# Attention block of eight images: output weight folded into the values, quotient formed on the channel side

## The edit

- `w_vp` is applied to the normalised input, so that the values carry the output weight: the transposes of L767 and L774 become products, and the product of L875 goes. The kernel writes its output with channels on partitions; the host turns it back.
- The quotient is `attn_T` times `inv_all`, in the misc bank. The inverse denominators of each query must then lie along the columns: VectorE turns `inv_den` in four 32x32 pieces between the maxima, and SyncE stores them to DRAM and spreads them over 64 partitions each.
- The differences of neighbouring key blocks are taken of the raw input once (`x_steps`: VectorE for images 2 and 3 ahead of the first maxima, GpSimd for 4 to 7), and ScalarE scales them (`scale_steps`) in place of VectorE's L573.
- The residual is `xn` plus one bias column; the tiles that L562 and L567 made go.
- In the last image VectorE alone finishes from `attn`. GpSimd's and ScalarE's orders are rearranged.

```diff
-            def turn_values_by_rows(s, to):
+            def project_values_by_rows(s, to):
                 for tt in range(PAIRS):
                     for r in range(2):
                         rows = slice(r * C, (r + 1) * C)
-                        turned = nc.tensor.transpose(to[:, r * HALF + tt * C:r * HALF + (tt + 1) * C],
-                                                     keyed[s % 2][rows, tt * P:(tt + 1) * P], identity[rows, rows])
-                turned.then_inc(turned_made, 1)
+                        product = nc.tensor.matmul(to[:, r * HALF + tt * C:r * HALF + (tt + 1) * C],
+                                                   xn[s][rows, tt * P:(tt + 1) * P], w_vp[rows, rows], start=True, stop=True)
+                product.then_inc(values_made, 1)
...
-            def project_outcome(b):
-                pe.wait_ge(attn_copied, b + 1)
-                for tt in range(PAIRS):
-                    for cols in column_halves():
-                        queries = slice(tt * P + cols.start, tt * P + cols.stop)
-                        product = nc.tensor.matmul(misc[cols, tt * P:(tt + 1) * P], attn_T[b % 2][:, queries],
-                                                   w_vp[:, :], start=True, stop=True)
-                product.then_inc(y_made, 1)
...
             def divide(b):
-                dve.wait_ge(y_made, b + 1)
-                dve.wait_ge(inv_done, b + 1)
-                nc.vector.tensor_tensor(pixels(misc[:, :]), pixels(misc[:, :]),
-                                        inv_den[:, b, :].unsqueeze(2).to_broadcast([P, T, C]),
+                dve.wait_ge(var_eps_done, min(b + 5, BATCH))
+                dve.wait_ge(mean_done, min(b + 3, BATCH - 3))
+                dve.wait_ge(den_turned, b + 1)
+                dve.wait_ge(attn_copied, b + 1)
+                dve.wait_ge(inverse_spread[b % 2], 2 * DMA * (b // 2 + 1))
+                nc.vector.tensor_tensor(misc[:, :], attn_T[b % 2][:, :], inv_all[b % 2][:, :],
                                         ALU.mult).then_inc(y_mul_done, 1)
             def finish(b):
...
-                nc.vector.tensor_tensor(y_out[b % 2][:, :], misc[:, :], residual[b][:, :],
-                                        ALU.add).then_inc(y_done, 1)
+                nc.vector.scalar_tensor_tensor(y_out[b % 2][:, :], misc[:, :], bias_out[:, 0:1], xn[b][:, :],
+                                               ALU.add, ALU.add).then_inc(y_done, 1)
```

VectorE ahead of the first maxima, and its loop:

```diff
+            for z in (2, 3):
+                dve.wait_ge(xT_loaded[z], DMA)
+                nc.vector.tensor_tensor(x_steps[z - 2][:, :], x_T[z][:, 0:HALF - P], x_T[z][:, P:HALF],
+                                        ALU.subtract).then_inc(first_x_steps_done, 1)
             add_eps(1, wide[:, HALF + 3:HALF + 4])
...
             for b in range(1, LAST):
                 p, s, z = b + 1, b + 2, b + 3
                 reduce_chunk(p, 0, wide)
                 reduce_chunk(p, 1, wide)
+                if exists(z):
+                    copy_means(b)
+                if exists(s):
+                    add_eps(s, misc[:, VAR_COL])
                 if b >= 2:
                     divide(b - 2)
                     finish(b - 2)
                 reduce_chunk(p, 2, wide)
                 reduce_chunk(p, 3, wide)
+                turn_denominators(b - 1, misc)
                 reduce_chunk(p, 4, wide)
-                if exists(s):
-                    later_steps(s)
+                invert(b - 1)
+                turn_inverse(b - 1, (0,))
                 reduce_chunk(p, 5, wide)
-                turn_denominators(b - 1, misc)
+                turn_inverse(b - 1, (1, 2))
                 reduce_chunk(p, 6, wide)
```

GpSimd's loop:

```diff
             for b in range(1, LAST):
                 p, s = b + 1, b + 2
-                sum_probs(b - 1, T - 2)
+                if b > 1:
+                    sum_probs(b - 1, T - 3)
+                if b > 1:
+                    split_keys(p)
+                    sum_probs(b - 1, T - 2)
+                    sum_probs(b - 1, T - 1)
+                sum_probs(b, 1)
                 if exists(s):
                     rstd_of(s)
-                sum_probs(b - 1, T - 1)
-                for i in range(1, T - 2):
+                if b == 1:
+                    split_keys(p)
+                for i in range(2, T - 3):
                     sum_probs(b, i)
-                    if i == 3:
-                        split_keys(p)
```

ScalarE's loop:

```diff
             for b in range(1, LAST):
                 s, z = b + 2, b + 3
                 exp_tile(b, 0)
-                if exists(s):
-                    gain_of(s)
                 exp_tile(b, 1)
                 copy_attn(b - 1)
-                if exists(s):
-                    shift_of_image(s)
                 exp_tile(b, 2)
                 exp_tile(b, 3)
                 if exists(s):
+                    gain_of(s)
+                exp_tile(b, 4)
```

The end, on TensorE and on VectorE:

```diff
-            for h in range(2):
-                pe.wait_ge(attn_copied, b + 1 + h)
-                for k in range(2):
-                    tt = 2 * h + k
-                    product = nc.tensor.matmul(last_outcome(tt),
-                                               attn_T[b % 2][:, tt * P:(tt + 1) * P], w_vp[:, :], start=True,
-                                               stop=True)
-                    product.then_inc(last_y_made, 1)
...
+            nc.vector.transpose(last_den_T[:, :], wide[:, 0:HALF]).then_inc(den_turned, 1)
+            nc.vector.reciprocal(last_inv[:, :], last_den_T[:, 0:HALF:SQUARE]).then_inc(last_inv_done, 1)
+            nc.vector.transpose(inv_all[b % 2][:, :].rearrange("p (k i) -> p k i", i=SQUARE),
+                                last_inv[:, :].unsqueeze(2).to_broadcast([P, HALF // SQUARE, SQUARE])
+                                ).then_inc(last_inv_turned, 1)
             for h in range(2):
+                nc.vector.tensor_tensor(y_out[b % 2][:, half], attn[:, half], inv_all[b % 2][:, half],
+                                        ALU.mult).then_inc(last_mul_done, 1)
+                nc.vector.scalar_tensor_tensor(y_out[b % 2][:, half], y_out[b % 2][:, half], bias_out[:, 0:1],
+                                               xn[b][:, half], ALU.add, ALU.add).then_inc(last_y_done, 1)
```

More of the change, by code:

```diff
@@ L50, in attention_block @@
         minus_mean_of_group = packed[:, P:2 * P]
-        gamma_col, beta_col, bq_col, bk_col, bv_col = (packed[:, 2 * P + n:2 * P + n + 1] for n in range(COLUMNS))
+        gamma_col, beta_col, bq_col, bk_col, bv_col, bp_col = (packed[:, 2 * P + n:2 * P + n + 1] for n in range(COLUMNS))
         wq_turned = packed[0:C, CONSTS:CONSTS + P]
@@ L65, in attention_block @@
         key_shift = sb("key_shift", [P, 1])
[L66 to L69, removed]
+        bias_out = sb("bias_out", [P, 1])
         x_T = [sb(f"x_T{z}", [P, HALF]) for z in range(BATCH)]
         values = [sb(f"values{z}", [P, T * C]) for z in range(BATCH)]
-        residual = [sb(f"residual{z}", [P, T * C]) for z in range(BATCH)]
+        xn = [sb(f"xn{z}", [P, HALF]) for z in range(BATCH)]
+        x_steps = [sb(f"x_steps{z}", [P, HALF - P]) for z in range(2, BATCH)]
         sum_T = sb("sum_T", [P, BATCH])
@@ L82, in attention_block @@
         chunk_max = sb("chunk_max", [P, BATCH, SQUARE], fp32r)
-        inv_den = sb("inv_den", [P, BATCH, T])
+        inv_den = sb("inv_den", [P, BATCH, SQUARE])
         unused = [sb(f"unused{u}", [P, HALF]) for u in range(2)]
-        keyed = [sb(f"keyed{u}", [P, 2 * HALF]) for u in range(2)]
+        keyed = [sb(f"keyed{u}", [P, HALF]) for u in range(2)]
         q_first = sb("q_first", [P, PIXELS])
@@ L98, in attention_block @@
         den_T = [sb(f"den_T{u}", [P, PIXELS // DEN_TILES]) for u in range(2)]
-        y_out = [sb(f"y_out{u}", [P, T * C]) for u in range(2)]
+        inv_T = [sb(f"inv_T{u}", [SQUARE, P]) for u in range(2)]
+        inv_all = [sb(f"inv_all{u}", [P, HALF]) for u in range(2)]
+        last_den_T = sb("last_den_T", [P, HALF])
+        last_inv = sb("last_inv", [P, HALF // SQUARE])
+        y_out = [sb(f"y_out{u}", [P, HALF]) for u in range(2)]
         scores = [ps(f"scores{u}", [P, PIXELS]) for u in range(2)]
@@ L108, in attention_block @@
         weights_loaded = sem("weights_loaded")
-        rows_loaded = sem("rows_loaded")
         xT_loaded = [sem(f"xT_loaded{z}") for z in range(BATCH)]
         max_placed = [sem(f"max_placed{u}") for u in range(2)]
+        inverse_kept = sem("inverse_kept")
+        inverse_spread = [sem(f"inverse_spread{u}") for u in range(2)]
         y_stored = [sem(f"y_stored{u}") for u in range(2)]
@@ L185, in attention_block @@
         inv_done = sem("inv_done")
-        y_made = sem("y_made")
+        inv_turned = sem("inv_turned")
+        last_inv_done = sem("last_inv_done")
+        last_inv_turned = sem("last_inv_turned")
         y_mul_done = sem("y_mul_done")
         y_done = sem("y_done")
[L189 to L195, removed]
+        last_mul_done = sem("last_mul_done")
+        last_y_done = sem("last_y_done")
```

(143 more changed lines are left out.)

203 lines of the change are left out of this document (79 added, 124 removed).

## The computation

```python
xf = group_norm(x, gamma, beta).reshape(B, N, C)        # B=8, N=1024, C=64, 8 groups
q = xf @ wq + bq
k = xf @ wk + bk
v = xf @ wv + bv
attn = softmax(einsum('bnc,bmc->bnm', q, k) * C ** -0.5)
out = einsum('bnm,bmc->bnc', attn, v)
out = out @ wp + bp
return (xf + out).reshape(B, H, W, C)
```

## Where the time went without the edit

| what | value |
|---|---|
| time, median of 3 runs | 186.47 us (186.18 to 186.59) |
| profiled execution: time / span | 186.82 us / 184.9 us |
| TensorE (PE) busy | 174.3 us, 94% |
| GpSimd (POOL) busy | 143.1 us, 77% |
| VectorE (DVE) busy | 135.2 us, 73% |
| ScalarE (ACT) busy | 113.5 us, 61% |
| chain that ended last, by engine | PE 77%, DVE 13%, POOL 4%, ACT 3%, issue 1% |
| mean granted TensorE clock | 0.997 |

### Its profile

The page is one execution under the profiler, slowest core; times in us unless marked ns, Lnnn a source line. Parts: engine busy times, 40 slices in busy tenths (PEclk is TensorE's granted clock), DMA queues, the critical chain, the costliest instruction groups (busy, mean ns, idle before and its releaser), DMA issues.

```text
span 184.9 us, 3211 instructions
## 1 busy us (share of the span) xinstructions
PE 174.3 (94%) x1208; PEld 91.7 (50%) x1208; DVE 135.2 (73%) x191; ACT 113.5 (61%) x180; POOL 143.1 (77%) x85
## 2 busy tenths in 40 slices
PE   7989979899898999999999999999999999999992
PEld 7857545434543565436634655356533654444432
DVE  3269776578688986897697778898688864719863
ACT  3478296694986379754987188717972574056500
POOL 4249659996899989998999989998999899970000
PEclk9999999999999999999999999999999999999998
DMA  6830000000000001000100010000100010001002
GB/s 117 280 142 4 0 0 0 2 5 2 0 0 4 2 8 51 4 0 2 57 4 2 2 60 0 0 2 20 40 0 1 4 57 0 2 5 57 0 31 82
DMA packets 3262, 4.84 MB, mean 26 GB/s; under 512 B 704, under 2 KB 1328, under 8 KB 3248
## 3 DMA queue, kind: packets, MB, share of 16 engines
q1 hardware_dynamic: 3248, 4.65, 7.8%
HBM read 2.49 MB, written 2.10 MB: 25 GB/s over the span
## 4 chain that ended last, share of the span: by engine, by line
PE 77%; DVE 13%; POOL 4%; ACT 3%; issue 1%; DVEq 0%; ACTq 0%; POOLq 0%
PE attn L858 28%; PE scores L803 24%; PE wide L781 11%; DVE chunk_max L587 11%; POOL prob_sum L296 4%; PE misc L875 4%; PE scores L881 4%; PE misc L866 2%; DVE keyed L573 1%; PE scores L760 1%; ACT probs L435 1%; DVE y_out L736 1%; ACT q_hi L370 1%; PE misc L747 1%; ACT keyed L393 0%
## 5 line engine op out<-in xcount | busy, mean ns | idle before, releaser
L296 POOL TENSOR_TENSOR prob_sum<-prob_sum,probs 128x1024 f32<-128x1024 f32 x42 | 99.9, 2378 | 4.2 <-ACT probs L435 0.2
L587 DVE TENSOR_REDUCE chunk_max<-wide 128x1 fp32r<-128x1024 f32 x60 | 73.1, 1218 | 28.2 <-PE wide L781 28.2
L435 ACT ACTIVATE probs<-scores 128x1024 f32<-128x1024 f32 x64 | 63.4, 1024 | 33.5 <-PE scores L803 33.0
L858 PE MATMUL attn<-probs,values 128*64 128x512 f32 x256 | 61.7, 603 | 0.0
L781 PE MATMUL wide<-k_hi,q_hi 64*128 64x512 f32 x120 | 28.6, 473 | 3.4 <-DVE chunk_max L587 3.1
L858 PEld LDWEIGHTS attn<-probs,values 128*64 128x64 f32 x256 | 15.8, 136 | 25.8 <-issue 23.3
L803 PE MATMUL scores<-q_hi,key_hi 64*128 64x512 f32 x128 | 26.7, 412 | 0.9 <-ACT probs L435 0.8
L803 PE MATMUL scores<-q_lo,key_hi 64*128 64x512 f32 x128 | 25.4, 390 | 0.0
L803 PE MATMUL scores<-q_hi,key_lo 64*128 64x512 f32 x128 | 25.4, 390 | 0.0
L781 PEld LDWEIGHTS wide<-k_hi,q_hi 64*128 64x128 f32 x120 | 11.2, 183 | 25.2 <-DVE chunk_max L587 17.8
L296 POOL TENSOR_TENSOR prob_sum<-probs 128x1024 f32<-128x1024 f32 x7 | 16.8, 2400 | 6.3 <-ACT probs L435 6.3
(11 more groups left out here) (117 smaller groups left out, 177.0 us busy)
## 6 DMA issues: line engine op xcount, KB each, us to landing
x_T<-in_x_turned_dram SPq DMA_DIRECT2D x8, 256.0 KB, 5.6
out_dram<-y_out SPq DMA_DIRECT2D x7, 256.0 KB, 2.0
out_dram<-y_out SPq DMA_DIRECT2D x2, 128.0 KB, 1.7
max_rows<-max_T SPq DMA_DIRECT2D x14, 4.0 KB
packed<-in_packed_dram SPq DMA_DIRECT2D x1, 192.0 KB, 3.9
packed<-in_packed_dram SPq DMA_DIRECT2D x1, 130.5 KB, 2.7
bp_all<-in_bp_dram SPq DMA_DIRECT2D x1, 32.0 KB, 3.9
beta_all<-in_beta_dram SPq DMA_DIRECT2D x1, 32.0 KB, 4.6
```

What stands on the lines that cost most here:

```text
L296: nc.gpsimd.tensor_tensor(prob_sum[b % 2][:, :], so_far[:, :], probs[i][:, :], ALU.add).then_inc(sum_done, 1)
L435: nc.scalar.activation(probs[i][:, :], scores[flip_of(b, i)][:, :], ACT.Exp, scale=SCALE).then_inc(exp_done, 1)
L587: nc.vector.reduce_max(chunk_max[:, p, j:j + 1], made_in[:, :], AX.X).then_inc(max_done, 1)
L858: product = nc.tensor.matmul(attn[x_half * C:(x_half + 1) * C, :], values[b][:, t * C:(t + 1) * C], probs[i][:, x_half * HALF:(x_half + 1) ...
```

## Forecast, written ahead of the run

TensorE was taken to pace the loop, with GpSimd close behind. Loop gain 4.0 us (4.6 less 0.6 for the quotient's waits), minus 0.9 at the start, plus 0.8 at the end, made 3.9 us: 182.6 us, range 180.3 to 186.0.

## Timing with the edit

The kernel now needs 1.1% less time.

The changed kernel took 184.46 us, against 186.53 us for the kernel before on the same chip. The ratio is 0.9887, with a 95% interval of 0.9861 to 0.9913: about 1.1%, or 2.1 us, faster. Some executions on the chips used here fell into a slower state with a lower TensorE clock; ratios and the times given for experiments leave them out, and turns of the loop are compared only in stretches at full granted clock unless it is said otherwise.

A forecast was written before the change was run, and what follows sets the result against it.

The forecast's parts named there:

- TensorE sets the pace, and removing the product brings its 1.02 us: Loop: TensorE paces the 20.02 us turn; the outcome's projection takes 1.02 us of it on the chain, removed seven times.
- Products for transposes cost about twice 0.25 us: Loop: transposes turned into float32 products take about twice their 0.25 us, leaving about 0.77 us gain a turn, 4.6 in six.
- GpSimd caps the gain: Loop: GpSimd's unchanged 19.25 us of work a turn, idle only 0.77 us, caps the gain at about what TensorE gives up.
- The quotient waits for GpSimd and costs 0.6 us in all: Loop: the two-SBUF-input quotient waits for GpSimd, delays it some tenths, holds up the third maximum; 0.6 us off the gain.
- The start: Ahead of the first maxima: two VectorE differences of 384 columns, 0.46 us each on the chain, lose 0.9 us.
- The end: Kernel end: copy, last product and eight 1.63 us pieces give way to two turns, a reciprocal, four half-width operations; 0.8 us gained.

## Afterwards

### Why the prediction was right and wrong

**The main cause.** The kernel before went round in 20.0 us because two rings of waits had that length at once: TensorE's own work, with the projection of the outcome in it, and a ring from GpSimd's sums over VectorE's difference of key blocks (with two SBUF inputs it took 1.95 us and ended 0.42 us after GpSimd's sums; with one of them in PSUM it took 0.55 us) to the turned denominators, the last maxima and the next image's exponentials. The change took the product from the one and the difference from the other. In the kernel before, leaving out nearly all of the product left the turn at 19.99 us, giving the difference one PSUM input left it at 19.71 us, and both gave 19.05 us and a kernel of 180.48 to 181.28 us. The changed kernel keeps less of this, for two reasons. Its quotient again reads two SBUF tiles and falls behind GpSimd's sum, which makes one turn 21.11 us long; with one of the quotient's inputs in PSUM that turn took 20.02 us and the kernel 182.63 us instead of 184.46 us. And its other turns take 19.44 us, and still 19.38 and 19.32 us with the quotient released; why they stay above 19.05 us no run tested, but the products in place of transposes take 0.59 us more of the chain.

By stages, from marks in the two traces: the first GpSimd sum starts 0.57 us later (26.03 instead of 25.46); by the last weighed tiles of image 1 the kernel is 1.82 us ahead (57.89 instead of 59.71), so 2.39 us were won in between; the turn of the first quotient gives 1.11 us back; the next two turns win 1.14 us; the rest wins 0.50 us. That adds up to the 2.35 us by which VectorE ends earlier.

Of the 2.39 us, 1.47 us are there by the third pair of weighed tiles of image 0 (36.63 instead of 37.53), before the loop and its two rings begin. In the kernel before, ScalarE scaled the input of image 2 ahead of an exponential that TensorE then waited for; the changed kernel has the exponential first, 2.35 us earlier (32.93 instead of 35.28), and the four transposes of image 1's values that stood there are made earlier, as products. No run took this rearrangement alone, so what it is worth in the whole kernel stays open. In the stretch of the other 0.92 us lies the first difference that waited for GpSimd, which took 2.51 us before.

**Direction and range: right.** 182.6 us was forecast, in a range of 180.3 to 186.0 us, and 184.46 us measured. The forecast gain was 3.9 us; about half of it came. That it came to half, and not to less, is partly luck: 1.47 us of it were won ahead of the loop by an order of ScalarE and TensorE that had no term in the sum, and from the last weighed tiles of image 1 to the last exponential only 1.04 us were won (2.86 less 1.82).

**"TensorE sets the pace, and removing the product brings its 1.02 us": wrong.** A chain that lies on TensorE for most of a turn shows that TensorE's work fills the turn, not that less of it shortens the turn. With the product cut out of the kernel before, VectorE's difference took 2.61 us instead of 1.95 us and still ended some 0.4 us after GpSimd's sums; TensorE waited for VectorE instead of working, and the turn stayed at 19.99 us. With the difference released, cutting the product did shorten the turn, by 0.66 us (19.71 to 19.05).

**"Products for transposes cost about twice 0.25 us": mis-sized.** They stand on the chain with 0.84 us, 0.59 us more rather than 0.25 us. Besides, the 0.25 us came from a place ahead of the loop's turns. Within these turns the transposes did not stand on the chain: they and the query projection ran while TensorE would have waited for a maximum anyway (1.24 us of the chain were VectorE's there).

**"GpSimd caps the gain": half right.** It was no longer idle between its instructions in the changed loop, as forecast. But with the quotient released, cutting a sum of each image to 64 columns left the time where it was (182.54 against 182.63 us). GpSimd held up the loop by making VectorE's two-input operations wait, not by the amount of its work.

**"The quotient waits for GpSimd and costs 0.6 us in all": right mechanism, size too small.** The first quotient took 2.45 us and TensorE stood 1.99 us for `misc`, the PSUM bank that the quotient is written to; the next four took 0.78 to 1.00 us. With one of its inputs in PSUM instead of SBUF the kernel was about 1.8 us faster by the medians. The stall came at the denominators, which need the bank, and not at the third maximum as I had put it. The Trainium skill, page "SBUF — State Buffer", section "SBUF: two separate sides", states that a VectorE operation with two SBUF inputs and a GpSimd operation reading SBUF take the shared port pair as an exclusive lock for a whole instruction. The trace agrees: 2.45 us with two SBUF inputs, 0.70 us with one, and GpSimd's sum goes from 2.40 to 2.81 us when it is the one to wait.

**The start: near the size, wrong cause.** 0.9 us were forecast as lost to two differences ahead of the first maxima. They took 1.01 us together, but the first maximum began at 12.06 us, earlier than before (12.32): they ran while VectorE waited anyway. The 0.57 us were lost later: VectorE stood idle for 0.69 us before the seventh maximum, because the products for image 1's values and further filler products (17.95 to 19.43 us on the chain) had been put ahead of its chunk on TensorE. This is read from the trace; no run took it out.

**The end: the term was right, and another ate more.** From the last sum to VectorE's end, 5.79 us became 4.89 us, 0.90 us less, with 0.8 forecast. But the last exponential ended 2.86 us earlier (172.45 instead of 175.31) and the last sum only 1.45 us earlier: VectorE had waited until 163.50 for image 5's inverses, which SyncE spreads only after the last maxima are placed, and had the turning of inverses to do besides. So 1.41 us that had been won were lost there, by this reading mostly to the inverses' way through DRAM. No run tested this part.

### What to carry to other kernels

If one engine's work fills a loop's turn, look for a second ring of the same length before pricing a cut: the sign here was a VectorE operation that always ended just after GpSimd's instruction, however early it started. Cut both rings, and test the cuts singly and together, since singly they may show little or nothing. When GpSimd adds SBUF tiles all the time, give VectorE's operations on the path at most one SBUF input; and if a result shares a PSUM bank with what TensorE writes next, such a wait stops TensorE too.

### What was unexpected in the hardware

The wait for GpSimd acts like a clock: VectorE's start moved by a large part of a microsecond and its end did not, so work that was saved ahead of it turned up as a longer VectorE instruction (2.61 instead of 1.95 us) and not as idle time of VectorE in the profile. The long busy time of this small operation was a wait. With one input from PSUM the same 128x384 difference took 0.55 us in all five of its turns, while GpSimd ran on.
